# The attention product moved directly behind the scores and into the projections' PSUM bank, the query projection moved behind two transposes, the output rounded in front of the fourth exponential

## The chip, the cores and the metric

The kernel runs on one core of a Trainium2 chip. The metric is the device time of the whole program in microseconds (us), from its first to its last instruction with what lies around them; the time shown for a kernel is the median of several executions. Engines are named as in the profile: PE (TensorE, matmuls), PEld (TensorE's weight loads, which can overlap matmuls), DVE (VectorE), ACT (ScalarE), POOL (GpSimd) and SP (SyncE, which issues DMAs here).

## The reference

A decoder layer over 32 batches of 256 rows with 256 channels: linear attention, cross attention and a top-1 mixture of eight experts, each followed by a residual and a layer norm. The change is in the cross attention, which has 16 heads of 64 channels, 256 masked keys, and 77 unmasked grid keys. Cut to this part:

```python
k_new = concat([keys @ Wk.T + bk, key_grid @ Wgk.T + bgk])      # 256 + 77 keys, 16 heads of 64
v_new = concat([values @ Wv.T + bv, key_grid @ Wgv.T + bgv])
q = queries @ Wq.T + bq
att = einsum('bhqd,bhkd->bhqk', q, k_new) / sqrt(64)
att[..., :256] = where(attention_mask, -inf, att[..., :256])
out = einsum('bhqk,bhkd->bhqd', softmax(att), v_new)
out = out @ Wo.T + bo
```

## The kernel before

The stage of the change works on one batch in each of its 32 attending periods `p`; a period has eight steps `j`, one for each pair of heads. In step `j` of a period the following is done for the pair, and other work is placed between it: the linear attention and the values of the next batch ("front"), and the router of the batch before ("route"). All order is written out by hand in each engine's program, and semaphores connect the engines.

PE's program for a step is: `scores` (four score matrices of 128 rows by 333 keys, for two halves of the rows and two heads; each is an fp32 product that the profile shows as two matmuls, with 64 rows of the array to each head); `queries` (the query projection of the next pair, six matmuls of rounded and remainder parts, into columns 0 to S of the bank `proj`); `weighted_values` (probabilities times values of the pair before, twelve matmuls with 64 columns of the array to each head, into the bank `score[0]`); `others` (the work of the neighbouring batches, into the banks `score[1]` to `score[3]`); `transposes` 0 and 1 (three 128x128 transposes each); `keys` (the key projection of the pair after next, six matmuls, into `proj`); transposes 2; `output` (the pair before times Wo, six matmuls, into `o_proj`); transposes 3. The banks `prt[0]` and `prt[1]` take the transposes in turn. In the prediction T0 to T3 are the four groups of transposes, and V is `weighted_values`.

For each score matrix DVE adds the mask and takes a row extreme (`mask_scores`), ACT takes the exponential and its sum (`exponential`), DVE inverts the sum (`invert`), and POOL (matrices 0 and 2) or DVE (1 and 3) multiplies by it (`weigh`). A transposed matrix is copied by ACT (`copy_transposed`). V's result is rounded by ACT (`round_output`), and DVE takes the remainder (`output_rest`, semaphore `o_ready`); `output` needs both. ACT copies each key or query projection out of `proj` (`keys`, `queries`).

DVE's program for a step has four `mask_scores`, `invert` and `weigh` 1, `invert` 2, the router's parts of steps 1, 2, 3, 6 and 7 (`residual`, `attended`, `tokens`, `choice`, `top_weight`), `invert` and `weigh` 3, `output_rest`, and then the linear attention's parts; that of step 2 (`query_features`) ends in `lin_kv`, which is read from `score[3]` and must be out before the scores of step 3 take that bank. ACT's program is exponentials 0 and 1, `queries`, exponentials 2 and 3, `round_output`, `others`, `copy_transposed` 0 and 1, `keys`, `copy_transposed` 2 and 3. In step 6 ACT's `others` has the rounding of the next batch's `x1_t`.

Of the kernel before, what the change touches and what calls it, by code (L numbers as in the profile page):

```python
# [15 lines left out]
ALU = mybir.AluOpType  # L16
# [362 lines left out]
def attention_and_router(nc, io, consts, weights, half_pow, slots_dram, gk_dram, gv_dram):  # L379

    with ExitStack() as ctx:
# [244 lines left out]
        def _(pe):  # L626
# [61 lines left out]

            def scores(p, j):
                wait(pe, masked_ready, STEPS * p + 4 * j)  # L690
                wait(pe, o_ready, PAIRS * p + j - 1)
                pe.wait_ge(k_ready, PAIRS * p + j + 1)
                pe.wait_ge(q_ready, PAIRS * p + j + 1)
                pe.wait_ge(gk_loaded[j % RING], 16 * (PAIRS // RING * p + j // RING + 1))
                for t in range(TT):
                    for i in range(2):
                        m = 2 * t + i
                        if m > 0:
                            if j == 0:
                                clear(p - 1, PAIRS - 1, m)  # L700
                            else:
                                clear(p, j - 1, m)
                        pe.matmul(score[m][:, 0:NK], q_s[half(i), j % RING, t * P:t * P + P],  # L703
                                  k_s[half(i), j % RING, :], start=True, stop=True).then_inc(score_full, 1)

            def queries(b, j):
                pe.wait_ge(k_ready, PAIRS * b + j + 1)
                multiply(proj[:, 0:S], part(wq, slice(j * P, j * P + P)), x1_t, KC).then_inc(q_full, 1)

# [19 lines left out]
            def weighted_values(b, j):  # L729

                if j % (PAIRS // 2) == 0:
                    pe.wait_ge(v_ready, value_at(b, 3 if j else 2))
                    pe.wait_ge(gv_loaded[1 if j else 0], 16 * b + 16)
                pe.wait_ge(prob_t_ready, STEPS * b + 4 * j + 4)
                for k in range(3):
                    rows = KT_TILES[k]
                    for i in range(2):
                        h = 2 * j + i
                        mm = pe.matmul(score[0][half(i), 0:S], v_s[0:rows, k, h * DK:h * DK + DK],  # L739
                                       prob_t[0:rows, i, k, :], start=(k == 0), stop=(k == 2))  # L740
                mm.then_inc(out_full, 1)

# [84 lines left out]
            def period(p):  # L827
                attend, front, route = parts(p)
                for j in range(PAIRS):
                    if attend:  # L830
                        scores(p, j)
                    if j < PAIRS - 1 and attend:
                        queries(p, j + 1)
                    if j == PAIRS - 1 and front:
                        pe.wait_ge(x1_split, p + 2)
                        queries(p + 1, 0)
                    if attend:
                        pe.wait_ge(masked_ready, STEPS * p + 4 * j + 1)
                    if j == 0 and route:
                        if not attend:  # L840
                            pe.wait_ge(o_ready, PAIRS * p - 1)
                        weighted_values(p - 1, PAIRS - 1)
                    if j > 0 and attend:
                        weighted_values(p, j - 1)
                    others(p, j)
                    if attend:
                        transposes(p, j, 0)
                        transposes(p, j, 1)
                    if j < PAIRS - 2 and attend:
                        keys(p, j + 2)  # L850
                    if j >= PAIRS - 2 and front:
                        keys(p + 1, j - PAIRS + 2)
                    if attend:
                        transposes(p, j, 2)
                    if j == 0 and route:
                        output(p - 1, PAIRS - 1)
                    if j > 0 and attend:
                        output(p, j - 1)
                    if attend:
                        transposes(p, j, 3)  # L860

# [5 lines left out]
        def _(act):  # L867
# [32 lines left out]

            def round_output(b, j):
                act.wait_ge(out_full, PAIRS * b + j + 1)
                act.activation(o_t[0][:, :], score[0][:, 0:S], ACT.Copy).then_inc(o_rounded, 1)

            def others(p, j):
                attend, front, route = parts(p)
                n = p + 1
                if j == 0 and attend:
                    values(p, 1, 1)
                if j == 1 and front:  # L910
                    for t in range(TT):
                        act.wait_ge(lin_kv_full, TT * n + t + 1)
                        act.activation(lin_v[:, t, :, 0:P], score[1 + t][:, C:2 * C].rearrange("p (k c) -> p k c", k=KC),
                                       ACT.Copy)
                        act.activation(e_x[:, t, :], score[1 + t][:, 0:C], ACT.Exp).then_inc(exp_ready, 1)
                if j == 2 and front:
                    for k in range(KC):
                        act.wait_ge(lin_q_full, KC * n + k + 1)
                        act.activation(e_x[:, TT + k, :], score[1 + k][:, 0:S], ACT.Exp).then_inc(exp_ready, 1)
                if j == 4:  # L920
                    if attend:
                        values(p, 3, 2)
                    if front:
                        act.wait_ge(lin_t_full, n + 1)
                        act.activation(flat(lin_at), score[1][:, :], ACT.Copy).then_inc(lin_at_ready, 1)
                    if route:
                        act.wait_ge(tok_t_full, p)
                        act.activation(flat(tok_t), score[3][:, :], ACT.Copy).then_inc(tok_t_ready, 1)
                if j == 6:
                    if route:  # L930
                        act.wait_ge(rel_ready, p)
                        act.activation(e_rel[:, :, :], rel[:, :, :], ACT.Exp).then_inc(e_rel_ready, 1)
                    if front:
                        values(n, 0, 2)
                        act.wait_ge(x1_t_full, n + 1)
                        act.activation(flat(x1_t[0]), score[1][:, :], ACT.Copy).then_inc(x1_rounded, 1)
                if j == 7 and front:
                    values(n, 2, 1)

            def period(p):  # L940
                attend, front, route = parts(p)
                for j in range(PAIRS):
                    if attend:
                        exponential(p, j, 0)
                        exponential(p, j, 1)
                    if j < PAIRS - 1 and attend:
                        queries(p, j + 1)
                    if j == PAIRS - 1 and front:
                        queries(p + 1, 0)
                    if attend:  # L950
                        exponential(p, j, 2)
                        exponential(p, j, 3)
                    if j == 0 and route:
                        round_output(p - 1, PAIRS - 1)
                    if j > 0 and attend:
                        round_output(p, j - 1)
                    others(p, j)
                    if attend:
                        copy_transposed(p, j, 0)
                        copy_transposed(p, j, 1)  # L960
                    if j < PAIRS - 2 and attend:
                        keys(p, j + 2)
                    if j >= PAIRS - 2 and front:
                        keys(p + 1, j - PAIRS + 2)
                    if attend:
                        copy_transposed(p, j, 2)
                        copy_transposed(p, j, 3)

            act.wait_ge(pool_zeros, 2)
# [4 lines left out]
        def _(dve):  # L974
# [39 lines left out]

            def output_rest(b, j):
                dve.wait_ge(o_rounded, PAIRS * b + j + 1)
                dve.tensor_tensor(o_t[1][:, :], score[0][:, 0:S], plain(o_t[0][:, :]), ALU.subtract  # L1017
                                  ).then_inc(o_ready, 1)

            def feature(n, i, ps, dst, link):  # L1020
# [117 lines left out]
            def period(p):  # L1138
# [5 lines left out]
                for j in range(PAIRS):  # L1144
# [8 lines left out]
                    if attend:  # L1153
                        invert(p, j, 1)
                        weigh(p, j, 1)
                        invert(p, j, 2)
                    if route:
                        if j == 1:
                            residual(p - 1, rlink)
# [8 lines left out]
                    if attend:  # L1168
                        invert(p, j, 3)
                        weigh(p, j, 3)  # L1170
                    if j == 0 and route:
                        output_rest(p - 1, PAIRS - 1)
                    if j > 0 and attend:
                        output_rest(p, j - 1)
                    if front:
                        if j == 1:
                            key_features(p + 1, link)
# [525 lines left out]
```

## Time and profile before

| | us |
|---|---|
| median of 3 executions | 2639.03 (2638.08 to 2642.4) |
| the profiled execution's own time | 2639.82 |
| its span, first to last instruction | 2637.9 |
| busy: PE / PEld | 2554.8 (97%) / 2018.9 (77%) |
| busy: DVE / ACT / POOL | 1663.3 (63%) / 1658.8 (63%) / 1468.0 (56%) |

A matmul's duration in the trace reaches over the start of the next one, since matmuls are pipelined, so a busy PE may still lose time between two of them; the distance from one start to the next tells how fast PE gets on. An entry in brackets at the end of a row is the idle time of that engine in front of the instruction, and what ended it; "issue" is time in which the engine waited for nothing that the profile shows.

### The profile page before, as it was taken

The page shows a single profiled execution, that of the slowest core. Times are in us where ns is not written, and L with a number is a line of the kernel's source. Part 1 is how long each engine was busy: PE and PEld are TensorE (multiplying, and loading weights), DVE is VectorE, ACT ScalarE, POOL GpSimd, SP SyncE. Part 2 cuts the span into 40 slices and gives each one's busy share as a digit, 9 for nine tenths or more (in the row PEclk, how much of TensorE's full clock was granted, in tenths as well). Part 3 has the DMA queues.
Part 4 walks back from the last instruction along what each step waited for, and adds up shares of the span by engine and source line. Part 5 has one row for each costly group of instructions (what it writes and reads, how often), then busy time and mean ns, then how long its engine had stood idle before and what let it go on. Part 6 is the DMA issues. An engine that isn't in the chain of part 4 may idle for free. (4 is left out here: it accounts for less than half of the span.)

```text
span 2637.9 us, 64807 instructions
## 1 busy us (share of the span) xinstructions
PE 2554.8 (97%) x17680; PEld 2018.9 (77%) x17680; DVE 1663.3 (63%) x6261; ACT 1658.8 (63%) x4560; POOL 1468.0 (56%) x1446
## 2 busy tenths in 40 slices
PE   7979999999999999999999999999999999994998
PEld 6857777777777777777777777777777777773997
DVE  3335666666666666666666666666666666653675
ACT  3336666666666666666666666666666666663664
POOL 1125666666666666666666666666666666652122
PEclk9989999999999999999999999999999999996999
DMA  7651111111111111111111111111111111102341
GB/s 262 216 184 38 47 50 49 47 41 41 41 47 46 47 42 48 43 45 44 42 43 44 43 44 40 44 42 41 41 32 38 44 42 42 38 24 76 137 168 69
DMA packets 119966, 165.39 MB, mean 63 GB/s; under 512 B 55574, under 2 KB 69910, under 8 KB 117742
## 3 DMA queue, kind: packets, MB, share of 16 engines
q1 hardware_dynamic: 106350, 142.77, 18.0%
q0 software_dynamic: 6656, 11.93, 1.2%
q10 hardware_dynamic: 6912, 10.10, 1.1%
q8 instruction: 24, 0.39, 0.1%
q14 instruction: 24, 0.20, 0.0%
HBM read 115.83 MB, written 58.03 MB: 66 GB/s over the span
## 5 line engine op out<-in xcount | busy, mean ns | idle before, releaser
L1260 POOL TENSOR_SCALAR prob<-prob,inv_total 128x333 f32<-128x333 f32 x512 | 597.6, 1167 | 676.8 <-DVE inv_total L1007 672.8
L1001 DVE CUSTOM_DVE_ANT_0 masked<-score,mask_add 128x333 f32<-128x333 f32 x1024 | 475.7, 502 | 588.1 <-PE score L703 569.9
L890 ACT ACTIVATE prob<-masked,low 128x333 f32<-128x333 f32 x1024 | 576.1, 565 | 253.8 <-DVE low L1001 253.8
L897 ACT ACTIVATE prob_t<-prt 128x384 f32<-128x384 f32 x1024 | 476.4, 494 | 278.5 <-PE prt L726 276.7
L726 PE MATMUL prt<-consts,prob 128*128 128x128 f32 x3072 | 466.5, 274 | 2.5 <-POOL prob L1260 2.1
L739 PE MATMUL score<-prob_t,v_s 128*64 128x256 f32 (+1 forms) x3072 | 388.6, 387 | 0.9 <-ACT prob_t L897 0.7
L726 PEld LDWEIGHTS prt<-consts,prob 128*128 128x128 f32 x3072 | 355.1, 141 | 25.8 <-issue 3.3
L703 PE MATMUL score<-k_s,q_s 64*128 64x333 f32 x2048 | 362.1, 470 | 0.0
L1234 POOL TENSOR_SCALAR mask_add<-mask_in 128x1024 bf16<-128x1024 uint8 x256 | 274.5, 1072 | 27.8 <-DMA mask_in<-in_mask 6.3
L739 PEld LDWEIGHTS score<-prob_t,v_s 128*64 128x64 f32 (+1 forms) x3072 | 198.1, 136 | 109.8 <-issue 0.9
L1012 DVE TENSOR_SCALAR prob<-prob,inv_total 128x333 f32<-128x333 f32 x512 | 242.3, 473 | 18.2
L703 PEld LDWEIGHTS score<-k_s,q_s 64*128 64x128 f32 x2048 | 181.1, 187 | 88.1 <-issue 43.9
L1007 DVE RECIPROCAL inv_total<-total 128x1 f32<-128x1 f32 x1024 | 162.2, 158 | 83.9 <-ACT prob L890 80.7
L890 ACT ACTIVATION_READ_ACCUMULATOR prob<-masked,low 128x1 f32 x1024 | 192.7, 188 | 0.0
L637 PEld LDWEIGHTS proj<-x_t_hi,wq_hi 128*128 128x128 f32 x512 | 96.0, 188 | 118.5 <-issue 117.7
L637 PE MATMUL proj<-x_t_hi,wq_hi 128*128 128x256 f32 x512 | 171.2, 334 | 0.6 <-ACT k_s L871 0.6
L637 PE MATMUL o_proj<-wo_hi,o_t_hi 128*128 128x256 f32 x512 | 166.8, 326 | 4.3 <-DVE o_t_lo L1017 4.2
L637 PE MATMUL proj<-f_t_hi,wk_hi 128*128 128x256 f32 x512 | 165.9, 324 | 0.0
L883 ACT ACTIVATE v_s<-score 128x512 f32<-128x512 f32 x128 | 76.6, 598 | 127.0 <-PE score L637 127.0
L637 PE MATMUL proj<-f_t_hi,wk_lo 128*128 128x256 f32 x512 | 144.5, 282 | 0.0
L637 PE MATMUL o_proj<-wo_hi,o_t_lo 128*128 128x256 f32 x512 | 144.1, 282 | 0.0
L637 PE MATMUL proj<-f_t_lo,wk_hi 128*128 128x256 f32 x512 | 143.9, 281 | 0.0
(199 smaller groups left out, 5687.5 us busy)
## 6 DMA issues: line engine op xcount, KB each, us to landing
mask_in<-in_mask SPq DMA_DIRECT2D x128, 256.0 KB, 2.8
v_s<-gv_dram SPq DMA_DIRECT2D x64, 154.0 KB
k_s<-gk_dram SPq DMA_DIRECT2D x256, 38.5 KB, 1.8
gk_dram<-gk_out ACTq DMA_DIRECT2D x40, 231.0 KB, 4.0
slots_dram<-row SPq DMA_DIRECT2D x16, 514.0 KB, 8.3
slots_in<-slots_dram SPq DMA_DIRECT2D x8, 1028.0 KB, 5.7
gv_dram<-gv_out SPq DMA_DIRECT2D x16, 512.0 KB, 3.2
x_t_in<-in_x_t SPq DMA_DIRECT2D x32, 256.0 KB, 2.6
```

Of the source, the lines that this page charges most:

```text
L637: mm = pe.matmul(out, x[:, k], y[:, k], start=first and at == 0, stop=last and at == n - 1, **how)
L703: pe.matmul(score[m][:, 0:NK], q_s[half(i), j % RING, t * P:t * P + P], k_s[half(i), j % RING, :], start=True, stop=True).then_inc(score_f ...
L726: mm = pe.transpose(prt[m % 2][:, k * P:k * P + P], prob[:, m, k * P:k * P + P], ident)
L739: mm = pe.matmul(score[0][half(i), 0:S], v_s[0:rows, k, h * DK:h * DK + DK], prob_t[0:rows, i, k, :], start=(k == 0), stop=(k == 2))
L883: act.activation(v_s[:, t, cols], score[k][:, :], ACT.Copy).then_inc(v_ready, 1)
L890: act.activation(prob[:, m, 0:NK], masked[:, m, :], ACT.Exp, bias=low[:, c:c + 1], scale=-1.0, accum_out=total[:, c:c + 1]).then_inc(prob_ ...
L897: act.activation(prob_t[:, i, :, t * P:t * P + P], prt[m % 2][:, 0:PW].rearrange("p (k q) -> p k q", k=3), ACT.Copy).then_inc(prob_t_ready, 1)
L1001: dve.tensor_tensor_reduce(masked[:, m, :], score[m][:, 0:NK], mask_add[:, c % (4 * RING), :], -SCALE, 3e38, ALU.add, ALU.min, low[:, c:c ...
L1007: dve.reciprocal(inv_total[:, c:c + 1], total[:, c:c + 1]).then_inc(inv_ready, 1)
L1012: dve.tensor_scalar(prob[:, m, 0:NK], prob[:, m, 0:NK], inv_total[:, c:c + 1], None, ALU.mult).then_inc(dve_weighted, 1)
L1234: pool.tensor_scalar(mask_add[:, slot:slot + 4, 0:S], mask_in[:, u % 2, half_at:half_at + 4, :], MASKED, 1.0, ALU.mult, ALU.mult).then_inc ...
L1260: pool.tensor_scalar(prob[:, m, 0:NK], prob[:, m, 0:NK], inv_total[:, c:c + 1], None, ALU.mult).then_inc(pool_weighted, 1)
```

## The change

The diff does these things. V's output goes into columns S to 2S of `proj` instead of `score[0]`, and the two readers of it (`round_output`, `output_rest`) follow. On PE, V follows the scores directly; `queries` stands between T1 and T2, where `keys` stood; `keys` stands behind `output`, in front of T3. The scores no longer wait for `o_ready`; `queries` does, and V waits for the key projection's copy (`k_ready`). On ACT, `round_output` stands in front of the fourth exponential, the copy of the queries behind the first two copies of transposes, the rounding of `x1_t` (step 6) behind that, and the copy of the keys between the last two copies of transposes. On DVE, `output_rest` stands behind `invert` 2, in front of the router's parts and of `invert` and `weigh` 3. No instruction that computes is added or removed.

```diff
@@ PE
             def scores(p, j):
                 wait(pe, masked_ready, STEPS * p + 4 * j)
-                wait(pe, o_ready, PAIRS * p + j - 1)
...
             def queries(b, j):
+                wait(pe, o_ready, PAIRS * b + j - 1)
                 pe.wait_ge(k_ready, PAIRS * b + j + 1)
...
                 pe.wait_ge(prob_t_ready, STEPS * b + 4 * j + 4)
+                pe.wait_ge(k_ready, min(PAIRS * b + j + 3, PAIRS * B) if isinstance(b, int) else PAIRS * b + j + 3)
...
-                        mm = pe.matmul(score[0][half(i), 0:S], v_s[0:rows, k, h * DK:h * DK + DK],
+                        mm = pe.matmul(proj[half(i), S:2 * S], v_s[0:rows, k, h * DK:h * DK + DK],
...
                     if attend:
                         scores(p, j)
-                    if j < PAIRS - 1 and attend:
-                        queries(p, j + 1)
-                    if j == PAIRS - 1 and front:
-                        pe.wait_ge(x1_split, p + 2)
-                        queries(p + 1, 0)
-                    if attend:
-                        pe.wait_ge(masked_ready, STEPS * p + 4 * j + 1)
                     if j == 0 and route:
-                        if not attend:
-                            pe.wait_ge(o_ready, PAIRS * p - 1)
                         weighted_values(p - 1, PAIRS - 1)
...
                         transposes(p, j, 0)
                         transposes(p, j, 1)
-                    if j < PAIRS - 2 and attend:
-                        keys(p, j + 2)
-                    if j >= PAIRS - 2 and front:
-                        keys(p + 1, j - PAIRS + 2)
+                    if j < PAIRS - 1 and attend:
+                        queries(p, j + 1)
+                    if j == PAIRS - 1 and front:
+                        pe.wait_ge(x1_split, p + 2)
+                        queries(p + 1, 0)
                     if attend:
                         transposes(p, j, 2)
                     if j == 0 and route:
                         output(p - 1, PAIRS - 1)
                     if j > 0 and attend:
                         output(p, j - 1)
+                    if j < PAIRS - 2 and attend:
+                        keys(p, j + 2)
+                    if j >= PAIRS - 2 and front:
+                        keys(p + 1, j - PAIRS + 2)
@@ ACT
-                act.activation(o_t[0][:, :], score[0][:, 0:S], ACT.Copy).then_inc(o_rounded, 1)
+                act.activation(o_t[0][:, :], proj[:, S:2 * S], ACT.Copy).then_inc(o_rounded, 1)
+
+            def round_x1(n):
+                act.wait_ge(x1_t_full, n + 1)
+                act.activation(flat(x1_t[0]), score[1][:, :], ACT.Copy).then_inc(x1_rounded, 1)
...
                         values(n, 0, 2)
-                        act.wait_ge(x1_t_full, n + 1)
-                        act.activation(flat(x1_t[0]), score[1][:, :], ACT.Copy).then_inc(x1_rounded, 1)
...
                     if attend:
                         exponential(p, j, 0)
                         exponential(p, j, 1)
+                        exponential(p, j, 2)
+                    if j == 0 and route:
+                        round_output(p - 1, PAIRS - 1)
+                    if j > 0 and attend:
+                        round_output(p, j - 1)
+                    if attend:
+                        exponential(p, j, 3)
+                    others(p, j)
+                    if attend:
+                        copy_transposed(p, j, 0)
+                        copy_transposed(p, j, 1)
                     if j < PAIRS - 1 and attend:
                         queries(p, j + 1)
                     if j == PAIRS - 1 and front:
                         queries(p + 1, 0)
+                    if j == 6 and front:
+                        round_x1(p + 1)
                     if attend:
-                        exponential(p, j, 2)
-                        exponential(p, j, 3)
-                    if j == 0 and route:
-                        round_output(p - 1, PAIRS - 1)
-                    if j > 0 and attend:
-                        round_output(p, j - 1)
-                    others(p, j)
-                    if attend:
-                        copy_transposed(p, j, 0)
-                        copy_transposed(p, j, 1)
+                        copy_transposed(p, j, 2)
                     if j < PAIRS - 2 and attend:
                         keys(p, j + 2)
                     if j >= PAIRS - 2 and front:
                         keys(p + 1, j - PAIRS + 2)
                     if attend:
-                        copy_transposed(p, j, 2)
                         copy_transposed(p, j, 3)
@@ DVE
-                dve.tensor_tensor(o_t[1][:, :], score[0][:, 0:S], plain(o_t[0][:, :]), ALU.subtract
+                dve.tensor_tensor(o_t[1][:, :], proj[:, S:2 * S], plain(o_t[0][:, :]), ALU.subtract
...
                         invert(p, j, 2)
+                    if j == 0 and route:
+                        output_rest(p - 1, PAIRS - 1)
+                    if j > 0 and attend:
+                        output_rest(p, j - 1)
                     if route:
                         if j == 1:
                             residual(p - 1, rlink)
...
                         invert(p, j, 3)
                         weigh(p, j, 3)
-                    if j == 0 and route:
-                        output_rest(p - 1, PAIRS - 1)
-                    if j > 0 and attend:
-                        output_rest(p, j - 1)
```

## Rows read from the trace of the kernel before

**Rows 1.** Busy time by engine in one whole period of eight steps.

```profile
core 0: us, PE busy (x) PEld busy (x) DVE busy (x) ACT busy (x) POOL busy (x), PEclk, DMA share, GB/s
1147.67:1217.12 69.45, 69.45 (x497) 54.14 (x496) 45.88 (x185) 46.65 (x134) 43.95 (x44) 1.00 0.16 44
```

**Rows 2.** Costliest groups of the page: the query projection's first weight loads.

```profile
L637 PEld LDWEIGHTS proj<-x_t_hi,wq_hi 128*128 128x128 f32 x512 | 96.0, 188 | 118.5 <-issue 117.7
```

**Rows 3.** Timeline of step 0 of that period, PE alone (start us, us).

```profile
1147.67 1.39 PE L703 MATMUL score<-k_s,q_s 64*128 64x333 f32 x8
1148.99 0.39 PE L637 MATMUL proj<-x_t_hi,wq_hi 128*128 128x256 f32 x1
1149.22 0.28 PE L637 MATMUL proj<-x_t_lo,wq_hi 128*128 128x256 f32 x1
...
1149.69 0.28 PE L637 MATMUL proj<-x_t_hi,wq_lo 128*128 128x256 f32 x1
1149.90 1.52 PE L739 MATMUL score<-prob_t,v_s 128*64 128x256 f32 x12
1151.35 0.50 PE L637 MATMUL score<-wv_hi,f_t_hi 128*128 128x512 f32 x1
...
1152.85 0.81 PE L726 MATMUL prt<-consts,prob 128*128 128x128 f32 x6
1153.42 0.36 PE L637 MATMUL proj<-f_t_hi,wk_hi 128*128 128x256 f32 x1
...
1154.22 0.49 PE L726 MATMUL prt<-consts,prob 128*128 128x128 f32 x3
...
1155.68 0.55 PE L703 MATMUL score<-k_s,q_s 64*128 64x333 f32 x2
```

**Rows 4.** What ended the idle time before instructions on `o_proj` (us, times).

```profile
  DVE o_t_lo L1017: 12.7, 36
```

**Rows 5.** Timeline of step 2 of that period, from its third inversion on.

```profile
1168.86 0.16 DVE L1007 RECIPROCAL inv_total<-total 128x1 f32<-128x1 f32 x1 [0.20 <-ACT prob L890]
...
1172.57 0.41 DVE L1017 TENSOR_TENSOR o_t_lo<-score,o_t_hi 128x256 fp32r<-128x256 f32 x1
...
1173.04 0.19 PEld L637 LDWEIGHTS o_proj<-wo_hi,o_t_hi 128*128 128x128 f32 x1 [0.15 <-DVE o_t_lo L1017]
...
1174.43 0.49 DVE L1036 TENSOR_TENSOR lin_kv<-score,consts 128x136 f32<-128x136 f32 x2
```

**Rows 6.** Timeline of step 3 of that period, all engines.

```profile
1174.27 1.53 PE L703 MATMUL score<-k_s,q_s 64*128 64x333 f32 x8
...
1176.93 1.18 POOL L1260 TENSOR_SCALAR prob<-prob,inv_total 128x333 f32<-128x333 f32 x1 [2.64 <-DVE inv_total L1007]
1176.96 0.46 ACT L876 ACTIVATE q_s<-proj,col_bias 128x256 f32<-128x256 f32 x1
...
1177.32 0.56 ACT L890 ACTIVATE prob<-masked,low 128x333 f32<-128x333 f32 x1
1177.41 0.40 DVE L1012 TENSOR_SCALAR prob<-prob,inv_total 128x333 f32<-128x333 f32 x1
...
1178.43 0.37 ACT L903 ACTIVATE o_t_hi<-score 128x256 fp32r<-128x256 f32 x1
...
1179.12 0.82 PE L726 MATMUL prt<-consts,prob 128*128 128x128 f32 x6
...
1179.61 0.40 DVE L1017 TENSOR_TENSOR o_t_lo<-score,o_t_hi 128x256 fp32r<-128x256 f32 x1
```

**Rows 7.** Timeline of step 6 of that period, PE alone: keys, then T2.

```profile
1206.29 0.36 PE L637 MATMUL proj<-f_t_hi,wk_hi 128*128 128x256 f32 x1
...
1207.16 0.54 PE L726 MATMUL prt<-consts,prob 128*128 128x128 f32 x3
```

**Rows 8.** Timeline of step 1 of the last attending period, which has no front.

```profile
2339.18 1.12 POOL L1260 TENSOR_SCALAR prob<-prob,inv_total 128x333 f32<-128x333 f32 x1 [4.31 <-DVE inv_total L1007]
...
2340.45 0.85 PE L726 MATMUL prt<-consts,prob 128*128 128x128 f32 x6 [0.29 <-POOL prob L1260]
...
2343.86 0.36 PE L637 MATMUL o_proj<-wo_hi,o_t_hi 128*128 128x256 f32 x1 [1.45 <-DVE o_t_lo L1017]
```

## The prediction

> **What bounds the kernel now.** I read the busy time by stretch first. One period of the attention stage lasts 69.45 us; PE is busy in all of it at a granted clock of 1.00 (the 2.4 GHz level), and DVE, ACT and POOL in 44 to 47 us of it [rows 1]. So PE sets the pace, and what counts is the distance from one of its starts to the next. A busy PE is not a PE at its best, though: the page lists 117.7 us in which the weight loads sat idle in front of the query projection, waiting for nothing that the profile shows [rows 2]. Some of that belongs to any run of matmuls, so I then read one step of PE's timeline, start to start [rows 3]. Step 0 is: scores 1.32 us (1147.67 to 1148.99), queries 0.91 (to 1149.90), V 1.45 (to 1151.35), others 1.50 (to 1152.85), T0 and T1 0.57 (to 1153.42), keys 0.80 (to 1154.22), and T2, output, T3 and the way to the next scores 1.46 (to 1155.68): 8.01 in all.
>
> Queries and keys are the same six matmuls, yet one takes 0.91 and the other 0.80. The pace inside the queries is (1149.69 - 1149.22) / 4 = 0.118, so six are worth 0.71, and 0.20 goes on entering and leaving: 0.11 behind the scores, where the second matmul follows the first by 0.23 and not 0.118, and 0.09 in front of V. The scores use 64 rows of the array to a head, the queries the whole array, V 64 columns to a head, the others the whole array again. Each of these two borders costs about 0.1, and the queries stand between them.
>
> **The change part by part.**
>
> *Queries away from between scores and V.* The step loses 0.91 there. Between T1 and T2 the queries take the 0.80 that the keys take there now; the keys follow the output, six matmuls of one kind behind six of the same kind, at the pace: 0.71. So 0.91 + 0.80 becomes 0.80 + 0.71, a gain of 0.20 a step, and with 8 x 32 = 256 steps 51 us. This takes for granted that V behind the scores waits as long as the queries do now (inside the 1.32) and loads its weights as it does behind the queries (inside the 1.45). No row shows that border. Its bounds: a border that costs nothing gives another 0.2 (the size of the queries' own two borders), 102 us in all; a border that costs both of them again eats the 0.20, and nothing is gained. I take the same cost as now, since the border that is nearest (scores to queries) also follows the 64-row matmuls, and keep both ends.
>
> The Trainium skill, page TensorEngine Tiling (Array Packing), section Key Properties, says that changing the tiling mode drains the array. By that rule the border from 64-row to 64-column tiles is one drain like the others, four of them in a step become three, and the sum stands; the end without any cost would not occur. Rows 3 agree as far as borders to and from the whole array go.
>
> *What the output waits for.* PE's weight loads waited 12.7 us in 36 places for the remainder of V's result [rows 4]. In step 2 that is 0.15 [rows 5], or 4.5 us over the 30 periods that have both neighbours; the other 8.2 lies mostly in the last period, where the remainder stands behind the router's part on DVE (1.45 of matmul idle in one step [rows 8]). Ahead of the router's part it is ready long before. In the last period the step then waits for POOL and for `weigh` 3 instead, so I take half of the 8.2: 4.5 + 4 = 8.5 us.
>
> *What comes back in step 3.* DVE works without a break through step 2 up to `lin_kv`, which ends at 1174.92 [rows 5], 0.65 after the scores of step 3 began; these last 1.53 instead of 1.39, so they already stall 0.14 for it [rows 6]. PE's step 2 becomes 0.20 + 0.15 shorter; DVE's chain only by the 0.20 that `invert` 2 waited for the third exponential [rows 5], which no longer stands behind the query copy. The stall grows by 0.15: 4.5 us in 30 periods come back. If DVE gained nothing, 6 us more would.
>
> *Step 6.* T2 follows the keys' start by 0.87 there [rows 7] against 0.80 in step 0, since ACT rounds `x1_t` in front of its copies of transposes. That rounding now stands behind two of them: 0.07 x 31 = 2 us.
>
> *Costed at nothing.* The moved waits. Step 3 has the least other work in front of T0, so I check it, on the clock of rows 6. T0's first matmul moves from 1179.12 to 1178.21 and back by the larger stall to 1178.36. POOL's product ends at 1178.11, and in the last period a T0 that waited for POOL began 0.15 behind POOL's end (2340.30 to 2340.45 [rows 8]): 1178.26, so 0.10 is left. V ends early enough for `round_output`: the third exponential starts at 1176.96 in place of the query copy, ends at 1177.52, the rounding (0.37) by 1177.9; DVE has `weigh` 1 and `invert` 2 behind it at 1177.97, the remainder (0.40) at 1178.37. The queries start 0.57 behind T0, at 1178.9, so their wait for `o_ready` has 0.5 to spare; behind it on PE would stand T2, output, keys and T3. The fourth exponential, behind the rounding, still comes 0.1 earlier than now, and T3 is later than now in the step. V's new wait for the key copy: ACT copies the keys in front of its last copy of transposes, for which V waits anyway. No DMA is moved; SP's grid loads follow the scores and V as before.
>
> The sum: 51 + 8.5 - 4.5 + 2 = 57 us, from the profiled execution's 2639.8 to 2582.8. That execution lies 0.8 above the median, so 2582.
>
> **The rivals.**
>
> *The chains to the transposes become the bound* (faster, less). PE arrives at T0 0.91 earlier in every step, with 0.10 to spare in step 3. If POOL's products or ACT's copies of transposes came 0.1 late on average, 26 us of the gain would go: about 2608; at 0.15 2620. For it: ACT's `others` stand in front of its copies in five steps. Against: these start when PE's matmuls end, and move with them.
>
> *The direct border costs twice*: 51 us are lost, 2633, no change to speak of. For it only that no row shows it.
>
> *The border costs nothing*: 2582 - 51 = 2531.
>
> *Slower: V and the projections in one bank.* The queries can't start before V's result has been read by two engines, in turn. If the remainder stayed where it ends now (1180.01 in step 3 [rows 6]) the queries would wait 1.1 us there. It decides from 57 / 256 = 0.22 us of waiting in a mean step on, which is 0.7 beyond the time worked out above; at 0.35 the time is 2582 + 90 = 2672. For it: DVE is a queue that includes router work, and the remainder waits for ACT in it. Against: all of that work is now behind the remainder.
>
> The Trainium skill speaks against the change here: Perfetto Trace Analysis, section Optimizing Tensor Performance, wants independent groups of matmuls in rotating banks, so that the evacuation of one overlaps the next. By that rule the queries stand exposed to V's evacuation; by rows 6 the transposes run in that time, so that the wait is covered.
>
> **How the numbers follow.** The forecast 0.70, with 2568 to 2596 as its own range (half or all of the waits of the last period, `lin_kv`, a few hundredths at any border). The late chains 0.13, the double border 0.05, the free border 0.05, slower 0.07. The range 2560 to 2612 leaves out the last three, 0.17, and the last part of the chains. About 0.2% (5 us) is what this kernel's measurement can tell from no change. Faster: 0.70 + 0.13 + 0.05, and most of the double border (2633 is 0.2% below): 0.89 with rounding; same 0.04; slower 0.07.
>
> **What would show it.** Right: scores to V 1.32 and V to others 1.45 start to start; queries 0.80 between T1 and T2; output to T3 0.71 longer; step 0 about 7.80; scores of step 3 at about 1.7; the waits for `o_t_lo` gone. Wrong: a V that starts much later or earlier than 1.32 behind the scores (the border), T0 or T2 with idle time that POOL or ACT ended, queries that DVE's remainder ended, or scores of step 3 beyond 1.9 us.

## The result, and the profile after

The changed kernel takes 2594.97 us (median of four runs, 2593.59 to 2596.48) against 2640.06 (four runs, 2638.08 to 2642.4): a ratio of 0.9832, 95% interval 0.982 to 0.9843. It is faster by 45 us where 57 were forecast, and lies inside the range. The profiled executions give 2639.82 and 2593.98, 45.8 less; the rest is worked out from these two.

First the busy time by engine in one whole period, to be read beside [rows 1]:

```profile
core 0: us, PE busy (x) PEld busy (x) DVE busy (x) ACT busy (x) POOL busy (x), PEclk, DMA share, GB/s
1131.51:1199.57 68.06, 67.81 (x498) 53.69 (x497) 46.50 (x185) 46.54 (x135) 43.93 (x44) 1.00 0.17 46
```

The period is 1.39 us shorter, and PE isn't busy in all of it any more: 0.25 us are missing. The timeline of the steps tells where. Step 0 of that period, PE alone (start us, us), beside [rows 3]:

```profile
1131.51 1.39 PE L702 MATMUL score<-k_s,q_s 64*128 64x333 f32 x8
1132.83 1.52 PE L740 MATMUL proj<-prob_t,v_s 128*64 128x256 f32 x12
1134.28 0.50 PE L637 MATMUL score<-wv_hi,f_t_hi 128*128 128x512 f32 x1
...
1135.78 0.81 PE L726 MATMUL prt<-consts,prob 128*128 128x128 f32 x6
1136.35 0.36 PE L637 MATMUL proj<-x_t_hi,wq_hi 128*128 128x256 f32 x1
...
1137.17 0.54 PE L726 MATMUL prt<-consts,prob 128*128 128x128 f32 x3
1137.46 0.36 PE L637 MATMUL o_proj<-wo_hi,o_t_hi 128*128 128x256 f32 x1
...
1138.26 0.28 PE L637 MATMUL proj<-f_t_hi,wk_hi 128*128 128x256 f32 x1
...
1138.97 0.49 PE L726 MATMUL prt<-consts,prob 128*128 128x128 f32 x3
1139.39 0.55 PE L702 MATMUL score<-k_s,q_s 64*128 64x333 f32 x2
```

V starts 1.32 behind the scores and the others 1.45 behind V, both as forecast. The queries take 0.82 between T1 and T2, and the output and the keys 1.51 up to T3. The step lasts 7.88 in place of 8.01; the forecast was 7.80. The two waits that rows 2 and 4 gave for before stand so now, in the page and in the list of what ended the idle time before instructions on `o_proj` (us, times):

```profile
L740 PEld LDWEIGHTS proj<-prob_t,v_s 128*64 128x64 f32 (+1 forms) x3072 | 198.0, 136 | 192.0 <-issue 117.2
```

```profile
  DVE o_t_lo L1019: 2.3, 2
```

The 117 us in which weight loads sat idle for no reason that the profile shows have moved from the queries to V as they were: they belong to the one border behind the scores, which stays. The waits for `o_t_lo` are gone but for 2.3 us.

The step where PE is idle is step 7 (all engines, rows that matter):

```profile
1191.01 1.39 PE L702 MATMUL score<-k_s,q_s 64*128 64x333 f32 x8
...
1192.33 1.52 PE L740 MATMUL proj<-prob_t,v_s 128*64 128x256 f32 x12
...
1193.52 0.51 DVE L1003 CUSTOM_DVE_ANT_0 masked<-score,mask_add 128x333 f32<-128x333 f32 x1
...
1193.95 0.08 DVE L1003 DVE_READ_ACCUMULATOR2_ANT low<- 128x1 f32 x1
...
1194.09 0.40 PE L823 MATMUL score<-onehot,consts 128*128 128x16 f32 x2 [0.24 <-DVE low L1003]
```

and PE's waits over the whole run show it as (us, times, longest):

```profile
PE score L823 <- DVE low L1003: 7.6, 31, 0.3
```

The first of the others in this step is the router's rank, a few small matmuls that count tokens. It is written into `score[3]`, which is free only when DVE is through with the fourth score matrix (`low` is the row extreme), 3.02 behind the scores (1193.95 + 0.08). V lets the next matmul start at 2.77 (1.32 + 1.45). Before, the queries stood in between, and the rank began 3.68 behind the scores, too late to meet the mask.

The ledger by step, from scores to scores, as means over the 27 periods from the fourth to the thirtieth, worked out from PE's starts in the two traces (the forecast's terms are those of the prediction, 0.20 in every step, 0.15 more in step 2 and less in step 3, 0.07 more in step 6):

| step | before | after | change | forecast |
|---|---|---|---|---|
| 0 | 8.007 | 7.877 | -0.13 | -0.20 |
| 1 | 9.443 | 9.254 | -0.19 | -0.20 |
| 2 | 9.153 | 8.759 | -0.39 | -0.35 |
| 3 | 7.676 | 7.600 | -0.08 | -0.05 |
| 4 | 8.979 | 8.787 | -0.19 | -0.20 |
| 5 | 9.182 | 8.987 | -0.20 | -0.20 |
| 6 | 8.562 | 8.241 | -0.32 | -0.27 |
| 7 | 8.453 | 8.568 | +0.12 | -0.20 |
| period | 69.454 | 68.070 | -1.38 | -1.67 |

The thirty periods behind the first make -41.4 against -50. Around them: the first period +0.04, the way to its first scores +1.6, the seven steps of the last period -4.0, and the tail behind the last scores -1.9. Together -45.7, the difference of the two spans. The way to the first scores takes 179.5 to 185.1 us in the traces of these twelve kernels, so the 1.6 is not put down to the change.

### The profile page after: what moved, and what is told of

Same layout as the page of the kernel before. It is cut to its first block and busy times, and to the rows that moved or that the text cites. A ratio compares the mean times of both kernels' runs of the same rounds, so it can differ in the third digit from the quotient of the medians.

```text
span 2592.2 us, 64759 instructions
## 1 busy us (share of the span) xinstructions
PE 2499.6 (96%) x17680; PEld 2002.0 (77%) x17680; DVE 1675.4 (65%) x6261; ACT 1655.3 (64%) x4560; POOL 1468.1 (57%) x1446
## 5 line engine op out<-in xcount | busy, mean ns | idle before, releaser
L740 PE MATMUL proj<-prob_t,v_s 128*64 128x256 f32 (+1 forms) x3072 | 388.6, 388 | 0.6 <-ACT prob_t L894 0.6
L740 PEld LDWEIGHTS proj<-prob_t,v_s 128*64 128x64 f32 (+1 forms) x3072 | 198.0, 136 | 192.0 <-issue 117.2
L1014 DVE TENSOR_SCALAR prob<-prob,inv_total 128x333 f32<-128x333 f32 x512 | 271.6, 530 | 18.2
L868 ACT ACTIVATE k_s<-proj 128x256 f32<-128x256 f32 x256 | 98.7, 386 | 220.1 <-PE proj L637 220.1
L637 PE MATMUL proj<-x_t_hi,wq_hi 128*128 128x256 f32 x512 | 164.8, 322 | 0.0
L637 PE MATMUL proj<-f_t_hi,wk_hi 128*128 128x256 f32 x512 | 144.8, 283 | 0.8 <-ACT q_s L873 0.8
L637 PE MATMUL o_proj<-wo_lo,o_t_hi 128*128 128x256 f32 x512 | 143.3, 280 | 0.0
```

Source lines behind the costliest of these rows:

```text
L637: mm = pe.matmul(out, x[:, k], y[:, k], start=first and at == 0, stop=last and at == n - 1, **how)
L740: mm = pe.matmul(proj[half(i), S:2 * S], v_s[0:rows, k, h * DK:h * DK + DK], prob_t[0:rows, i, k, :], start=(k == 0), stop=(k == 2))
L1014: dve.tensor_scalar(prob[:, m, 0:NK], prob[:, m, 0:NK], inv_total[:, c:c + 1], None, ALU.mult).then_inc(dve_weighted, 1)
```

## The experiments

Ten kernels, in three groups; the kernels of a group ran on one chip beside the kernel before. The early rounding, the late rounding, the rank and the narrow matmul between scores and V ran where the kernel before took 2637.59 us (nine runs); the narrow control, V in `score[0]`, the copies and `attended` where it took 2639.85 (nine runs); the two wide ones where it took 2638.39 (one run). Step lengths are means as above.

**Only the early rounding, in the old order** (against the kernel before; on DVE `output_rest` moves behind `invert` 2 in the same way):

```
                         exponential(p, j, 2)
-                        exponential(p, j, 3)
                     if j == 0 and route:
                         round_output(p - 1, PAIRS - 1)
...
+                    if attend:
+                        exponential(p, j, 3)
```

> The kernel before, with only the rounding moved: round_output in front of the fourth exponential and output_rest behind invert 2; PE's order, the banks and the other copies as before. If the gain of the change is the border that the queries left (0.20 us a step, my theory), this brings next to nothing: the waits for o_t_lo (12.7 us in the profile before) fall below 3 us, but the fourth exponential then waits for V, which ends 3.75 us into the step, and DVE's chain of step 2 with it, so the scores of step 3 stall more: 2633 to 2645 us. If the gain came from the output being ready early (rival), at least 13 us of the 45 come here: 2627 us or less.

2664.08 us (2662.47 to 2665.78, four runs), 1.0098 of the kernel before (1.0082 to 1.0113): slower than both theories. Step 3 of one period:

```profile
1186.49 1.74 PE L703 MATMUL score<-k_s,q_s 64*128 64x333 f32 x8
...
1189.07 1.52 PE L739 MATMUL score<-prob_t,v_s 128*64 128x256 f32 x12
...
1190.63 0.38 ACT L903 ACTIVATE o_t_hi<-score 128x256 fp32r<-128x256 f32 x1 [0.43 <-PE score L739]
1190.91 0.56 ACT L890 ACTIVATE prob<-masked,low 128x333 f32<-128x333 f32 x1
1191.05 0.42 DVE L1018 TENSOR_TENSOR o_t_lo<-score,o_t_hi 128x256 fp32r<-128x256 f32 x1 [0.65 <-ACT o_t_hi L903]
```

V starts 2.58 behind the scores, because the queries are still in front of it (and the scores stall by more than before, 1.67 up to the queries against 1.46). ACT then stands 0.43 at the rounding, with the fourth exponential queued behind, and DVE 0.65 with the router's work behind. Step 3 grows from 7.68 to 8.13 and step 4 from 8.98 to 9.65, where the queries then start 2.00 behind the first score and not 1.32: the second and third score matrix need banks that DVE's late chain has still to read (`z`). Rounding early does make the remainder early (the waits for `o_t_lo` fall from 12.7 to 2.3 us, and step 2 from 9.15 to 8.96), but it needs V early as well: alone it costs 26 us.

**Only the new order, with the rounding late again** (against the changed kernel: the two moves above undone on ACT and DVE).

> The changed kernel with only the rounding put back: round_output behind the fourth exponential, output_rest behind weigh 3. My theory: V and the queries share a bank, so the queries then wait for the remainder, by some 0.3 us in step 0, 1.6, 2.0 and 1.1 in steps 1 to 3, 1.2 in step 6 and 1.0 in step 7, none in steps 4 and 5; less what the waits in steps 3 and 7 give back some 6.5 us a period, 2595 + 200 = 2795 us (2740 to 2830). If the wait for the bank does not matter (rival: only the border counts), 2595 to 2605 us.

2776.08 us (2774.22 to 2779.3, four runs), ratio 1.0518 (1.0502 to 1.0534), as expected. PE's waits, and step 1 of one period:

```profile
PE proj L637 <- DVE o_t_lo L1018: 135.8, 124, 2.7
```

```profile
1221.62 0.41 DVE L1018 TENSOR_TENSOR o_t_lo<-proj,o_t_hi 128x256 fp32r<-128x256 f32 x1
...
1222.09 0.38 PE L637 MATMUL proj<-x_t_hi,wq_hi 128*128 128x256 f32 x1 [0.99 <-DVE o_t_lo L1018]
```

This is the prediction's slower rival, made real: the remainder behind DVE's `weigh` 3 keeps the shared bank, and the queries pay. Neither half of the change gains anything by itself; they are worth 45 us together.

**The rank behind the values in step 7** (against the changed kernel):

```
                 if j == 7:
+                    if front:
+                        values(n, 2, fill(p, j, 1))
                     if route:
...
-                    if front:
-                        values(n, 2, fill(p, j, 1))
```

> The changed kernel with PE's other work of step 7 in another order: the values of the next batch first, the router's rank behind them. In the changed kernel the rank's first matmul starts 0.31 us late in step 7, since its bank score[3] is free only when the fourth mask is done, and V now ends 0.91 earlier. My theory: the values go into score[1], which is free by then, so 0.31 x 31 = 9.6 us come back: 2585 us. Rival: the wait only moves on (to T0, which needs POOL's product, or to the rank itself): 2594 to 2596 us.

2583.49 us (2582.23 to 2584.47, five runs), ratio 0.979 (0.9776 to 0.9803). Step 7:

```profile
1185.81 1.39 PE L702 MATMUL score<-k_s,q_s 64*128 64x333 f32 x8
1187.13 1.52 PE L740 MATMUL proj<-prob_t,v_s 128*64 128x256 f32 x12
1188.58 0.50 PE L637 MATMUL score<-wv_hi,f_t_hi 128*128 128x512 f32 x1
...
1190.08 0.29 PE L825 MATMUL score<-onehot,consts 128*128 128x16 f32 x2
```

Nothing waits; the step lasts 8.20 in place of 8.57, the other steps are within 0.003 of the changed kernel's. 0.37 x 31 = 11.5 us, of which the wait is 0.31 a step; in this order the others with T0 and T1 are also 0.05 shorter. The medians, each beside its own chip's kernel before, moved by 54.1 - 45.1 = 9.0. Either way that step's wait is most of the missing part of the forecast.

**A whole-array matmul put back between scores and V, narrow and wide, each with a control in front of the queries** (against the changed kernel; its result is overwritten):

```
+                pe.matmul(proj[:, S:S + 64], wq[0][:, 0, 0:P], wq[0][:, 0, 0:64], start=True, stop=True)
                 for k in range(3):
```

The wide one writes all of `proj[:, S:2 * S]`, 256 columns; the controls write `proj[:, 0:64]` and `proj[:, 0:S]` directly in front of `multiply` in `queries`.

> The changed kernel with one more matmul in front of V: whole array, 64 columns, rounded weights by themselves, into the columns that V then overwrites; it adds nothing to the output. It puts two borders (64 rows to whole array, whole array to 64 columns) where there is one. My theory: the matmul's own pace (0.06 to 0.11 us, as the transposes of 128 columns go at 0.11) and 0.20 us for the second border: V starts 1.58 to 1.63 us behind the scores and not 1.32, and with what step 7's wait gives back the time is 55 to 75 us longer, 2650 to 2670 us. Rival (the border costs nothing, the gain came from the order of the work): only its own pace, 2610 to 2622 us.

> The control to e4_full_between: the changed kernel with the same extra matmul (whole array, 64 columns, adds nothing to the output) in front of the queries, between T1 and the queries, where the array is whole on both sides. The one in front of V put V 0.23 us further behind the scores in every step. If 0.20 of it is the second border (my theory), the same matmul costs 0.03 to 0.08 here, so T1 to T2 grows from 0.79 or 0.82 by that, and the time by 8 to 20 us: 2603 to 2615 us. If it is the matmul's own price (rival), T1 to T2 grows by 0.2 and the time comes near that of the other: 2635 us or more.

> As e4_full_between, but the extra matmul in front of V has 256 columns, as the queries' have (it adds nothing to the output). The one of 64 columns cost 0.227 between the scores and V, and 0.111 in the control, where its own weight load, and not its 64 columns, set its pace; so the two together leave 0.12 or 0.20 for the second border open. My theory: the border is 0.20, of which 0.11 is a weight load that nothing hides, so 0.118 + 0.20 = 0.32 between the scores and V, 1.64 us from scores to V. Rival (0.12): 0.118 + 0.12 = 0.24, 1.56 us.

> The control to e9_wide_between: the same matmul of 256 columns in front of the queries, behind T1, the array whole on both sides. Both theories: the pace of the queries' own matmuls, 0.118 from its start to the queries' start (0.10 to 0.12 by the first start, which the trace shows a little late behind transposes); by my theory the other one costs 0.20 more than this, by the rival 0.12.

One run each. Narrow between: 2637.55 us; narrow control: 2616.36; wide between: 2652.59; wide control: 2613.93. The narrow one between, the narrow control, the wide one between, and the wide control up to T2 (four kernels):

```profile
1159.76 0.30 PE L736 MATMUL proj<-wq_hi 128*128 128x64 f32 x1
1159.99 1.52 PE L741 MATMUL proj<-prob_t,v_s 128*64 128x256 f32 x12
```

```profile
1157.86 0.28 PE L708 MATMUL proj<-wq_hi 128*128 128x64 f32 x1
1157.97 0.37 PE L637 MATMUL proj<-x_t_hi,wq_hi 128*128 128x256 f32 x1
```

```profile
1164.85 1.39 PE L702 MATMUL score<-k_s,q_s 64*128 64x333 f32 x8
1166.17 0.39 PE L736 MATMUL proj<-wq_hi 128*128 128x256 f32 x1
1166.49 1.52 PE L741 MATMUL proj<-prob_t,v_s 128*64 128x256 f32 x12
```

```profile
1155.26 0.36 PE L708 MATMUL proj<-wq_hi 128*128 128x256 f32 x1
...
1156.17 0.49 PE L727 MATMUL prt<-consts,prob 128*128 128x128 f32 x3
```

The narrow one delays V by 0.23, but it costs 0.11 among matmuls of its kind too, more than the 0.03 to 0.08 expected, so only 0.12 of it would be the borders' price. The first pair therefore fell between the theories, and the wide pair was made: 256 columns, as the queries have. Between scores and V it costs 0.32 start to start; in front of the queries, T1 to T2 in step 2 grows by 0.12 (0.79 to 0.91). The difference, 0.20, is what the prediction read for two borders from [rows 3]. The lengths of steps 2, 5 and 6 agree (0.19 to 0.20 between the two kernels). The times of the two differ by 38.7 us and not by 0.20 x 256 = 51, mainly since in steps 3 and 7 the matmul in front of V takes the place of a wait.

**The changed order with V in `score[0]` as before** (V's bank, the two readers, and the waits for `o_ready` and for the first mask go back to the kernel before).

> The changed kernel's order with V left in the bank score[0], and with the waits of before for it: V waits for the first mask, the scores for the remainder, the queries for neither. It asks what the move to the projections' bank is worth. My theory: V can begin only when DVE has masked the first scores, 1.53 us into the step and some 0.1 until PE goes on, so 1.6 instead of 1.32; 0.28 a step in 6 of 8 steps (steps 3 and 7 wait anyway), 32 times, 54 us: 2640 to 2655 us, the whole gain. Rival (the order alone is the gain, the bank does not matter): 2592 to 2600 us.

2655.43 us (2653.13 to 2656.29, four runs), ratio 1.0058 (1.0043 to 1.0073), at the upper end of what was expected. PE's waits, and one V:

```profile
PE score L739 <- DVE low L1005: 60.3, 255, 0.7
```

```profile
1169.39 1.52 PE L739 MATMUL score<-prob_t,v_s 128*64 128x256 f32 x12 [0.38 <-DVE low L1005]
```

V then starts 1.58 to 1.77 behind the scores, and the new order is slower than the old. Without the move into the projections' bank the order does not pay. `score[0]` is one of the scores' own banks, so this says nothing of a bank that V would have to itself.

**ACT's copies of transposes and queries in front of its `others` in steps 0, 4 and 7** (on top of the rank's move):

```
-                    others(p, j)
+                    if j not in (0, 4, 7):
+                        others(p, j)
...
                         round_x1(p + 1)
+                    if j in (0, 4, 7):
+                        others(p, j)
```

> The rank behind the values, as in e3_rank_last, and in steps 0, 4 and 7 ACT's other work behind its first two copies of transposes and its copy of the queries. In the changed kernel T2 waits for the first copy in steps 0 and 4, which stands behind the copies of values and of the linear attention: T1 to T2 0.82 and 0.84 against 0.79, and T2 to the output 0.30 against 0.25. My theory: 0.07 to 0.1 in each of the two steps, 31 times, 4 to 6 us: 2577 to 2580 us. Rival: the later copies hold up the banks score[1] to score[3] or T3, and it is no faster than 2583 us.

2578.34 us (2576.32 to 2578.95, five runs), ratio 0.9766 (0.9753 to 0.9779). Step 0, T2 and output:

```profile
1131.57 0.49 PE L726 MATMUL prt<-consts,prob 128*128 128x128 f32 x3
1131.81 0.36 PE L637 MATMUL o_proj<-wo_hi,o_t_hi 128*128 128x256 f32 x1
```

T2 lasts 0.24 up to the output in place of 0.29, and T1 to T2 is 0.80 in place of 0.82. Step 0 falls from 7.88 to 7.80, the forecast's value, and step 4 from 8.79 to 8.67. Over 31 periods that is 6 us; the medians, each beside its own chip's kernel before, moved by 61.5 - 54.1 = 7.4.

**DVE's `attended` behind the query features in step 2** (on top of that), so that `lin_kv` no longer stalls the scores of step 3.

> e6_copies_first with the router's part of step 2 on DVE (attended) moved behind the linear attention's (query_features). In the changed kernel the scores of step 3 take 1.58 us instead of 1.32, since lin_kv comes out at the end of DVE's chain of step 2, and attended is 2.6 us of that chain. My theory: lin_kv comes 2.5 us earlier, the 0.26 go, in 30 periods 8 us, so 2569 to 2572 us; DVE is through with attended before the masks of step 3. Rival: POOL's power of the router then comes late for step 3's rows, or T0 of step 3 waits for POOL (its product ends 0.1 in front of T0 now), and half or less is gained: 2574 us or more.

2576.34 us (2574.71 to 2580.46, five runs), ratio 0.9763 (0.975 to 0.9776), which can't be told from the version before it. Step 3:

```profile
1148.82 1.39 PE L702 MATMUL score<-k_s,q_s 64*128 64x333 f32 x8
1150.14 1.52 PE L740 MATMUL proj<-prob_t,v_s 128*64 128x256 f32 x12
...
1152.76 0.64 PEld L726 LDWEIGHTS prt<-consts,prob 128*128 128x128 f32 x6 [0.18 <-POOL prob L1265]
```

The stall at the scores is gone (1.32 to V), but T0, whose weight loads stand here, waited for POOL and starts 3.94 behind the scores. So the rival of the expectation came true: the step gives 0.07, and the next one takes 0.06 back. The last two versions are the fastest here, 61.5 and 63.5 us below the kernel before.

## Why the prediction was right, and where 11 us stayed

**PE sets the pace.** Right: the gains are PE's start-to-start distances, and no other engine became the bound but in the places named below.

**Two borders are worth 0.20 a step.** Right, and the size too. Steps 1 and 5, which nothing else touches, gain 0.19 and 0.20; the wide pair of experiments puts 0.20 back. V behind the scores waits exactly as long as the queries did (1.32, and 117.2 us of idle weight loads for 117.7), so the rivals of a free or a double border are out. The Trainium skill's rule that a change of tiling mode drains the array (TensorEngine Tiling (Array Packing), Key Properties) agrees with this trace as far as counts go: one border less, and the direct one costs as much as one to the whole array. What PE does at a border, and why it takes what it takes, no run here shows.

**The waits of the output.** Right: 12.7 us became 2.3. Step 2 gained 0.39 where 0.35 was forecast, and the last period 4.0 against some 5.4 (seven steps at 0.20 and 4 for the waits). The early rounding by itself, which moves no border, shows the term alone: 0.19 in step 2 and 3.7 us in the last period, some 9.4 us where 8.5 were forecast.

**Step 3 gives back.** Right, and nearly the size:

```profile
1157.40 1.65 PE L702 MATMUL score<-k_s,q_s 64*128 64x333 f32 x8
...
1157.67 0.50 DVE L1038 TENSOR_TENSOR lin_kv<-score,consts 128x136 f32<-128x136 f32 x2
...
1158.98 1.52 PE L740 MATMUL proj<-prob_t,v_s 128*64 128x256 f32 x12
...
1160.65 0.36 ACT L900 ACTIVATE o_t_hi<-proj 128x256 fp32r<-128x256 f32 x1
...
1161.46 0.82 PE L726 MATMUL prt<-consts,prob 128*128 128x128 f32 x6
```

`lin_kv` ends 0.77 after the scores began, against 0.65 before. The scores last 1.65, against 1.53 before and about 1.7 forecast: the stall grew by 0.12, where 0.15 was forecast. The rounding of V runs without a wait, and T0 does not meet POOL. The last experiment measured how near it was: T0 moved 0.12 forward (4.06 to 3.94) and waited. The 0.10 to spare was close.

**Step 6.** Right and a little small: 0.32 for 0.27.

**Costed at nothing: this is the step that failed.** "The moved waits" were checked in step 3 alone, since it has the least other work in front of T0. But the others are not only cover, they have waits of their own: each writes into score banks that the masks must have freed. In step 7 the first of them is the rank in `score[3]`, which needs the fourth mask, 3.02 behind the scores; with the queries gone from in front of it, PE arrives at 2.77. The first matmul comes 3.08 behind the scores, 0.31 late, and 31 such waits (0.314 in the mean) are 9.7 us of the 11. Moving the rank brought that back. The rest are small terms of both signs: step 0 and the two ends fell short, steps 2, 3 and 6 gave more than forecast. It was a third kind of case beside those that were weighed: neither a chain to the transposes nor the bank of V.

**The chains to the transposes** took a little. ACT's `others` in front of its copies hold T2 and the output in steps 0 and 4: 6 us by the step lengths, and gone when the copies go first. Only step 0's part, 2 us, is missing from the forecast: there T1 to T2 and T2 to the output took 0.80 and 0.25 before and take 0.82 and 0.30 now, while in step 4 they took 0.84 and 0.30 before as well. The prediction named this order of ACT's as what speaks for the rival, and priced it at 26 us or more for every step.

**The slower rival** was real but for the rounding. With the remainder left where it was, the queries waited 135.8 us, and the kernel took 138 us more than the kernel before beside it (some 180 more than the changed kernel). The Trainium skill's advice that independent groups of matmuls take turns in banks, so that evacuation overlaps the next group (Perfetto Trace Analysis, Optimizing Tensor Performance), fits that kernel, and not the changed one: there the transposes cover the evacuation. The only other bank that was tried, `score[0]`, cost 60 us in waits for the mask, but it is shared with the scores; what V would gain from a bank of its own no run shows.

**The two ends.** In the first period there is no V in front, and T0 of its step 0 waited for POOL's first product already before. The queries in front of it had cost nothing; behind T1 they cost their 0.8, and the keys then wait for ACT's copy of them. Before, and now (two kernels):

```profile
183.38 0.88 PE L726 MATMUL prt<-consts,prob 128*128 128x128 f32 x6
```

```profile
183.13 0.50 PE L637 MATMUL score<-wv_hi,f_t_hi 128*128 128x512 f32 x1 [0.62 <-DVE low L1003]
...
184.99 0.88 PE L726 MATMUL prt<-consts,prob 128*128 128x128 f32 x6 [0.20 <-POOL prob L1262]
...
187.12 0.39 PE L637 MATMUL proj<-f_t_hi,wk_hi 128*128 128x256 f32 x1 [0.24 <-ACT q_s L873]
```

POOL's product ends 3.81 behind the scores in both, and T0 starts 3.86 behind them in the kernel before (scores at 179.52) and 3.87 in the changed one (scores at 181.12); the others' wait for the mask in between costs nothing. The step went from 6.16 to 7.23 and ate what the other seven gained. The forecast had counted a gain of 0.20 there like anywhere.

## What to carry to other kernels

When a block of work is moved away from between two others, look at every place that it used to cover, in every step of the period, and at the waits of the work that now comes first; checking the step that looks tightest is not enough, as step 7 showed with 0.31 us. Read borders between shapes of matmuls from start-to-start distances: the same six matmuls at 0.91 between the borders, against 0.71 at their own pace, gave the gain of a step that nothing else touches to within 0.01. And when two edits share a bank, price each without the other: here one alone cost 26 us, the other alone 138, and both together gained 45.

## What the runs showed of the hardware that was not expected

A matmul of 64 columns costs 0.11 us among its neighbours of 256, which follow each other by 0.12: cutting it to a quarter saved almost nothing, so a short matmul is a poor probe for a border. That this is also why the two pairs above give different prices (0.12 and 0.20) is argued, not shown; the wide pair has the columns of the matmuls that the change moved.

DVE's scaling of the fourth product, the same 333 columns as the second, took 0.40 us in one place and 1.08 in the other:

```profile
1160.54 0.40 DVE L1014 TENSOR_SCALAR prob<-prob,inv_total 128x333 f32<-128x333 f32 x1
...
1162.60 1.08 DVE L1014 TENSOR_SCALAR prob<-prob,inv_total 128x333 f32<-128x333 f32 x1
```

```profile
1162.43 1.06 POOL L1236 TENSOR_SCALAR mask_add<-mask_in 128x1024 bf16<-128x1024 uint8 x1
```

The slow one began while POOL was converting a mask and ended 0.19 behind it. The changed kernel's trace has 60 places like this, about 1.1 us each, with the conversion under way as DVE began; in 30 others DVE began 0.1 ahead of POOL and took 0.40. POOL's own scaling of a product beside it does no such harm (0.40 at 1160.54, and at most 0.50 in 314 such places); its row-bias additions do, in part (about 0.7 or 0.9 in 61 places). No run was made on this, so that POOL holds DVE up there is argued from the overlap alone.
